# Raw weights of eight experts loaded during the attention, in a fused two-layer block on one Trainium2 core

### Which function is being tuned?

```python
x = x + tanh(g_xattn[0]) * L0_xattn(layernorm(x), ctx)   # 8 heads, l2-normed q and k, softmax
x = x + tanh(g_ffn[0])   * L0_ffn(layernorm(x))          # 32 experts, top 6 per token, and a shared expert
x = x + tanh(g_xattn[1]) * L1_xattn(layernorm(x), ctx)   # linear attention with a gate
x = x + tanh(g_ffn[1])   * L1_ffn(layernorm(x))          # 4-bit weights and low-rank parts
```

### What does the change do?

Eight experts (`EARLY`) get a buffer of their own, `early_raw`, in `head_attention`, in memory that the attention leaves free. SP loads one of them at each of the steps 7 to 14 of the attention, as the last thing of the step. POOL clears the part of it that no transfer writes, ahead of its own step 7. `finish_dispatch` then loads only experts 8 to 31; ACT and DVE read experts 0 to 7 from `early_raw`. The ring's slots are shifted by one, since slot 0 lies partly over the end of `early_raw`: experts 8 and 9 go to slots 1 and 2 at once, and expert 10 into slot 0 after `low(7)`. To make room, two small scratch tiles of `load_and_constants` are placed inside `tmp`, a tile of the attention. The shared weights are issued behind expert 9 where they were behind expert 1.

```diff
+EARLY = 8
-        bn = sb("bn", [P, NT, 6])
+        bn = scratch[:, 0, 0:6 * NT].rearrange("p (t n) -> p t n", t=NT)
-        g_in = sb("g_in", [P, 4])
+        g_in = scratch[:, 1, 0:4]
...
+        early_raw = sb("early_raw", [P, EARLY, SLICE])
...
-            staggered(flat([(1, load_heads), (0, store), (AHEAD + 3, spill)]))
+            staggered(flat([(1, load_heads), (0, store), (AHEAD + 3, spill)])
+                      + [(AHEAD + 2, EARLY, lambda e: load_expert(sp, i, e, early_raw[:, e, :], early_in))])
...
             staggered(flat([(2, high), (0, squares), (3, fill)]), 0, 7)
+            pool.wait_ge(vals_ready, 16 * 4)
+            nc.gpsimd.memset(early_raw[96:P, :, KT * 2 * F_EXP:], 0.0).then_inc(early_clear, 1)
+            pool.wait_ge(early_clear, 1)
             route.prepare_gpsimd(pool)
...
+        raw_of = lambda e: early_raw[:, e, :] if e < EARLY else raw[:, (e - EARLY + 1) % RAW, :]
...
-            for e in range(EXPERTS):
-                if e >= RAW:
-                    sp.wait_ge(w_low, e - RAW + 1)
-                load_expert(sp, i, e, raw[:, e % RAW, :], raw_in[e % RAW])
+            for e in range(EARLY, EXPERTS):
+                if e - EARLY >= RAW - 1:
+                    sp.wait_ge(w_low, max(EARLY, e - RAW + 1))
+                load_expert(sp, i, e, raw_of(e), raw_in[e % RAW])
...
-                if e == 1:
+                if e == EARLY + 1:
...
-                act.wait_ge(raw_in[e % RAW], 48 * (e // RAW + 1))
-                nc.scalar.copy(W[:, e, 0:SLICE], raw[:, e % RAW, :]).then_inc(w_high, 1)
+                if e < EARLY:
+                    act.wait_ge(early_in, 48 * EARLY)
+                else:
+                    act.wait_ge(raw_in[e % RAW], 48 * ((e - EARLY) // RAW + 1))
+                nc.scalar.copy(W[:, e, 0:SLICE], raw_of(e)).then_inc(w_high, 1)
...
-                nc.vector.tensor_tensor(W[:, e, SLICE:], raw[:, e % RAW, :], W[:, e, 0:SLICE].bitcast(F32),
+                nc.vector.tensor_tensor(W[:, e, SLICE:], raw_of(e), W[:, e, 0:SLICE].bitcast(F32),
```

More of the change, by code:

```diff
@@ L117, in cleared_scope, with load_and_constants @@
     return sb, sem
-def load_and_constants(nc, c, i, ctx_in, context_in, vals):
+def load_and_constants(nc, c, i, ctx_in, context_in, vals, scratch):
     with ExitStack() as ctx:
@@ L229, in head_attention @@
         floored_ready = ctx_of_route.enter_context(nc.semaphore("floored_ready"))
+        early_in, early_clear = (ctx_of_route.enter_context(nc.semaphore(n)) for n in ("early_in", "early_clear"))
         route = route_parts(nc, ctx_of_route, c, i, floored_ready)
@@ L282, in head_rows @@
             return slice(32 * head_of(w, j), 32 * head_of(w, j) + 32)
-        load_and_constants(nc, c, i, ctx_in, context_in, vals)
+        load_and_constants(nc, c, i, ctx_in, context_in, vals, tmp)
         def add_parts(with_engine, eng, t):
@@ L518, in _ @@
             staggered(flat([(AHEAD + 2, finish), (1, floor), (0, norm), (3, low), (2, scale)]) + first + second, 0, STEPS)
-        return route, STEPS
+        return route, STEPS, (early_raw, early_in)
 def norm_parts(nc, ctx, c, name, banks, start=0, keep=None, added=None):
@@ L968, in route_parts, with finish_dispatch @@
     return r
-def finish_dispatch(nc, c, i, route, begin):
+def finish_dispatch(nc, c, i, route, begin, early_raw, early_in):
     with ExitStack() as ctx:
@@ L1949, in flamingo @@
             c.position = early.enter_context(nc.sbuf_tensor("position", [P, P], F32))
-            route, begin = head_attention(nc, c, i, early, dram("split_dram", (NT, P, 4, D), F16), c.x_dram, c.ct_dram,
+            route, begin, early_experts = head_attention(nc, c, i, early, dram("split_dram", (NT, P, 4, D), F16), c.x_dram, c.ct_dram,
                                           c.xs_dram[EXPERTS * REGION:, :])
@@ L1953, in flamingo @@
             c.W = c.big[:, :].rearrange("p (e n) -> p e n", e=EXPERTS)
-            finish_dispatch(nc, c, i, route, begin)
+            finish_dispatch(nc, c, i, route, begin, *early_experts)
             expert_tiles(nc, c)
```

### Where does the old version spend its time?

One profiled execution on the slowest core, in us unless ns is written; L12 is line 12 of the kernel. 1 busy time (PEld: TensorE's weight loads), 2 busy tenths in 40 slices (PEclk: granted clock), 3 DMA queues, 4 the chain that ended last, 5 costly groups with the idle time before them and its releaser, 6 DMA issues. The chain is left out here.

```text
span 890.2 us, 16189 instructions
## 1 busy us (share of the span) xinstructions
PE 676.0 (76%) x4569; PEld 464.2 (52%) x4569; DVE 535.4 (60%) x1350; ACT 411.8 (46%) x795; POOL 347.5 (39%) x433
## 2 busy tenths in 40 slices
PE   1699999991355365999999999603958799689997
PEld 0232333330233234888888888502536578467775
DVE  4468887876784111566666666347994377763443
ACT  2589999851443232444444544302225454352222
POOL 4556563556777400456555555611220222010000
PEclk9999999855598677999999999856557999889999
DMA  5233333534878733454554554098640000000001
GB/s 190 65 96 96 125 108 119 186 119 137 240 220 250 222 94 88 128 159 141 157 157 147 152 153 129 1 336 256 242 177 1 0 1 0 0 1 24 14 9 47
DMA packets 98796, 106.69 MB, mean 120 GB/s; under 512 B 33717, under 2 KB 87050, under 8 KB 98080
## 3 DMA queue, kind: packets, MB, share of 16 engines
q1 hardware_dynamic: 85376, 77.82, 29.4%
q0 software_dynamic: 10752, 25.84, 7.9%
q10 hardware_dynamic: 2592, 2.10, 0.7%
HBM read 67.17 MB, written 47.13 MB: 128 GB/s over the span
## 5 line engine op out<-in xcount | busy, mean ns | idle before, releaser
L1190 POOL DMA_INDIRECT yt_dram<-XS,target x128 | 126.0, 984 | 148.5 <-ACT XS L1275 87.3
L444 ACT ACTIVATE probs<-ps 128x1024 f32<-128x1024 f32 x128 | 122.7, 1033 | 10.3 <-PE ps L387 10.2
L754 POOL DMA_INDIRECT xs_dram<-XS,slots x96 | 97.8, 1018 | 44.6 <-issue 28.0
L402 PE MATMUL ps<-probs,vals 128*32 128x256 f32 x1024 | 89.6, 426 | 1.9 <-DVE part L510 1.9
L651 PE MATMUL ps<-big,xh 128*128 x256 | 77.3, 302 | 6.8 <-issue 6.8
L652 PE MATMUL ps<-big,xh 128*128 x256 | 72.9, 285 | 0.0
L653 PE MATMUL ps<-big,xl 128*128 x256 | 71.1, 278 | 0.0
L1049 PE MATMUL ps<-shared_w,xt 128*128 128x384 f32 x64 | 33.1, 652 | 44.9 <-ACT xt L1083 44.9
L1284 DVE TENSOR_TENSOR xl<-ps,xh 128x512 fp32r<-128x512 f32 x64 | 44.2, 691 | 26.2 <-ACT xh L1254 24.0
L387 PE MATMUL ps<-q,k 32*128 32x256 f16 x512 | 53.5, 292 | 5.9 <-ACT probs L444 5.0
L651 PEld LDWEIGHTS ps<-big,xh 128*128 128x128 f32 x256 | 49.8, 195 | 14.8 <-issue 14.6
(11 more groups left out here) (273 smaller groups left out, 1781.1 us busy)
## 6 DMA issues: line engine op xcount, KB each, us to landing
XS<-xs_dram SPq DMA_DIRECT2D x128, 134.5 KB
parts_in<-yt_dram SPq DMA_DIRECT2D x16, 768.0 KB, 5.6
xs_dram<-xs_dram SPq DMA_DIRECT2D x32, 134.5 KB
split_dram<-split SPq DMA_DIRECT2D x16, 256.0 KB, 2.4
k<-split_dram SPq DMA_DIRECT2D x64, 64.0 KB, 2.3
q<-split_dram SPq DMA_DIRECT2D x64, 64.0 KB, 2.2
raw<-L_ffn_wg SPq DMA_DIRECT2D x32, 96.0 KB
raw<-L_ffn_wu SPq DMA_DIRECT2D x32, 96.0 KB
```

Of the source, the lines that this page charges most:

```text
L402: mm = nc.tensor.matmul(mix(r)[32 * j:32 * j + 32, mine // 2, :], vals[:, r4, k, mine, j, :], probs[:, w - k + j // 2, j % 2, k, :], start ...
L444: nc.scalar.activation(probs[:, w, :, :, :], scores(w % 2), ACT.Exp, scale=ALPHA).then_inc(exped, 1)
L754: nc.gpsimd.indirect_dma_start(out=c.xs_dram, out_offset=bass.IndirectOffsetOnAxis(ap=slots[:, t, j:j + 1], axis=0), in_=c.XS[:, t, :], in ...
L1190: nc.gpsimd.indirect_dma_start(out=c.yt_dram, out_offset=bass.IndirectOffsetOnAxis(ap=target[:, s // 2 % META, s % 2 * 2 + n:s % 2 * 2 + n ...
```

### How fast was the old version?

| | us |
|---|---|
| median of 3 runs | 890.32 |
| lowest and highest | 887.89, 892.06 |
| profiled execution, its own time | 892.16 |
| span of its instructions | 890.2 |

### Did it help?

Run time went down by 1.0%.

Twelve runs of the changed kernel have a median of 881.85 us (878.90 to 888.48), twelve of the kernel before, made beside them, 891.07 us (887.73 to 898.54). The ratio is 0.9898, with a 95% interval of 0.9871 to 0.9926: 9.1 us less. The profiled execution took 881.58 us, its span is 879.9.

What follows compares the result with a forecast made beforehand. It took `finish_dispatch` as bound first by data and DVE, then the ring, then SP at 6.0 us per expert. Removing DVE's waits moves the chain 7.2 us earlier, added work costing nothing: 890.32 - 7.2 = 883.1 us, range 878 to 887.5.

Steps and rivals of the forecast that it cites:

- DVE, not the loads, limits the gain: Start of `finish_dispatch`: DVE's routing up to `low(7)` allows 7.2 us, not the 19.5 us of the eight loads.
- expert 10's issue: SP's load into slot 0 after `low(7)`: forecast at 232.0 where it was at 238.34, 6.3 us earlier.
- SP's hole: In `finish_dispatch`, SP was forecast to be idle from about 219 to 232, a hole that the change leaves.
- The attention hides the loads: Early loads raise DMA's share from 0.37 to about 0.51 in the attention, costing nothing while heads come in time.
- 6.6 us of room: In the attention, tile 7's last heads could land 6.6 us later; 2.7 expected, 6.0 at worst.
- rival 4: Attention: heads come late behind the early loads, eating the gain (891) or making the kernel slower (895); chance 0.06.
- rival 3: The early transfers land only after the attention and so do nothing; chance 0.01, with the rival of new DVE waits.
- The ring order of the Trainium skill: Each engine takes descriptors in ring order, so attention heads issued behind an expert's load queue behind it.
- rival 1: More gain: the ring in `finish_dispatch` runs faster too, 4 us more, 879; chance 0.12.
- rival 2: Less gain: DVE finds new waits as PE's chain with ACT replaces half the old ones, 887; chance 0.19.
- so the shift stays: 7.2 us at the ring, at the paddings, at the last cast: From `curve(0)` on, order, ring, transfers and casts were unchanged, so 7.2 us would reach the end of `finish_dispatch`.
- the prediction's own test: Wrong if `low(7)` ends after 234, expert 10's shift differs at the last cast, or PE waits for q or k.

Runs made afterwards that it cites:

- e5: Changed kernel with DVE doing each of the first eight subtractions twice, the first into a place overwritten later; ratio 0.9973 of the kernel before, block 135.5 us.
- e7: Changed kernel with experts 10 to 17 loaded into `early_raw` slots as these are subtracted, three loads in flight at most; ratio 0.9847 of the kernel before, block 128.0 us.
- e3: Changed kernel with eight experts loaded early but unused, the old ring loading all 32; ratio 0.9999 of the kernel before, block 137.2 us.
- e4: Kernel before plus only the change's placement, scratch tiles and memset, no early loads, old ring; ratio 0.9998 of the kernel before, block 139.4 us.
- e2: Changed kernel run again with no edit; ratio 0.9910 of the kernel before, block 129.8 us.
- e1: Kernel before run again with no edit, against itself; ratio 0.9987, block 141.4 us.
- e8: Changed kernel with the 32 paddings issued after all loads; ratio 0.9691 of the kernel before, block 114.9 us.
- e9: Kernel before, without early loads, with the 32 paddings issued after all loads; ratio 0.9818 of the kernel before, block 122.0 us.

### Why the prediction came out as it did

**Right, with the sizes.** Times here count from the block's begin (212.46 before, 205.52 after).
- DVE, not the loads, limits the gain: expert 10's issue was forecast at 232.0 - 212.5 = 19.5 and came at 19.25; `low(9)` at 21.3, came at 20.9. e5 shows that it is DVE.
- SP's hole is there, 12.6 us long. What it is worth, e7 leaves open.
- The attention hides the loads: DMA's share 0.51 as forecast; heads landed after 2.4 us where the same stretch before has 2.3, against 6.6 us of room, and PE waits for no q or k between 88 and 200 (its waits there are for DVE and ACT). e3 and e4 measure the cost at nothing within 2 us, so the late heads (rival 4) fall; so does rival 3, as `low(0)` reads an early expert at 207.73. The ring order of the Trainium skill that the prediction cites (DMA: Bandwidth & Descriptors, "Queues, rings and completion order") does not contradict these 0.1 us, but a difference so small does not show it; the room hid it. The median of `q` from 84 to 158, before and after:

```profile
q<-split_dram SPq DMA_DIRECT2D x34, 64.0 KB, 2.3
```

```profile
q<-split_dram SPq DMA_DIRECT2D x35, 64.0 KB, 2.4
```

- The ring doesn't run faster by itself (rival 1): ACT still waits 4.18 and 1.46 us for experts 10 and 11, and the stretch from expert 10's issue to the first padding takes 39.7 and 40.1 us (e2) where the four with the old ring have 40.6 in the mean. Nor does DVE find new waits (rival 2).

**The step that missed: "so the shift stays: 7.2 us at the ring, at the paddings, at the last cast".** Between the two profiles the shift is 8.2 us at `curve(0)` (229.09 - 205.52 = 23.6, before 31.8) and then shrinks to 4.9 at the last cast (102.1 against 106.9): by the prediction's own test, wrong. Against the four profiles with the old ring it does hold: 8.4 us at the first padding, 8.2 at the last cast, 8.6 at the next block's load (after and e2 in the mean), near the 8 to 9 us that the ratios give. So the mechanism stands, and the term was too small by about 1.4 us, for two reasons that the rows show. Expert 10's load was taken at 4.47 us from issue to cast, and took 3.69 after (4.15 in e2; 4.4 to 5.0 in e1, e3 and e4). And the one profile read was on the quick side: up to expert 10's issue it took 25.9 us, where e1, e3 and e4 took 27.5, 26.4 and 27.5, as DVE waited there for ACT's casts for 5.6, 4.7 and 5.3 us and in it for 4.5. So against the mean of the four, the expert's issue alone moved by 7.7 us, not by 6.3. That the forecast of 883.1 came so near 881.85 is in part luck: the term was read off one execution, and the block of one and the same kernel took 134.8 us in that one and 141.4 in e1.

**Not settled.** Why the ring stretch takes 38.4 to 41.9 us in one and the same order. With the old ring it is longer where PE's granted clock is lower (38.4 us at 0.88, 40.4 at 0.79, 41.8 at 0.76, 41.9 at 0.65), but with the new one it isn't (after 39.7 at 0.71, e2 40.1 at 0.73, e5 40.5 at 0.75). A late begin of the block alone doesn't make it quick, as e5 begins as late as before.

### What carries over to other kernels?

Price a load that is taken off by what stands next in the order (here DVE's routing, which stands between the subtractions), not by the load's own length. Take the length of each stage from several executions: one profile mis-sized a term of some 8.6 us by 1.4. And look for the engine whose serial issues set the pace: SP's 6 us per expert stood in the same block, and moving the paddings gave twice as much.

### What was unexpected of the hardware?

The attention ended at two places, whatever the edit. In four of the fourteen profiles (before, e5, e8, e9) the block begins at 212.3 to 212.5, and PE's granted clock from 155 to 204 is 0.71 or 0.72; in the other ten it begins at 204.4 to 207.2, at 0.76 to 0.89. What decides it isn't known; both kinds were seen with the old ring and with the new one. The late four are also executions above the median of their runs, e8's by 8.4 us and e9's by 7.2. "Block" counts from the begin and leaves this out.
